# A graph-attention kernel on eight cores: the node list moved ahead of the last own group, the third gather first, and the own scores' diagonals moved to ScalarE

## The chip, the cores and the metric

The kernel runs on all 8 cores of one Trainium2 chip. Every core computes 512 of the 4096 output rows and the cores do not exchange anything. The metric is the device time in microseconds of the slowest core; the kernel before has a median of 153.89 us over 3 runs (153.2 to 159.63).

## The reference

The input is a feature matrix x of 4096 nodes by 128 features and a symmetric 0/1 adjacency matrix of 4096 by 4096, whose diagonal is one and in which few other entries are. Two graph layers follow each other, each with a residual and a layer norm:

```python
# layer 0: mean over the neighbours, then a linear map
a = (adj == 1); deg = a.sum(1)
x = layernorm(x + ((a @ x) / deg) @ W0.T + b0)
# layer 1: graph attention
Wh = x @ W1; f1 = Wh @ a1; f2 = Wh @ a2
e = leaky_relu(f1[:, None] + f2[None, :], 0.2)
e = where(adj > 0, e, -9e15)
x = layernorm(x + elu(softmax(e, axis=1) @ Wh))
```

## The kernel before, in words

**Who needs what.** A core's 512 own rows need layer 1's attention over their neighbours, and for each neighbour the whole of layer 0, so its full adjacency row. Only nodes that are a neighbour of some own row matter, some 1,400 of the 3,584 others. The kernel finds them on the chip, lists them, and gathers their rows from HBM in chunks of 128 nodes. Each record has the node's 512 entries towards the own rows, its 128 features and its 4096 adjacency entries; a gather has two parts, `rec_first` (the first 2,688 words of a record) and `rec_rest` (the other 2,048).

**The own part** (until about 50 us). SyncE's queue loads xt (the features, four transfers) and then `own_t` in eight groups `OWN_ORDER`, through five slots that share one buffer, `arena`, with the gathered records. TensorE projects x through W0 into `xparts`. For each own group, VectorE makes a 0/1 copy (`own_binary`, L895) and with ScalarE finds which nodes are reached (`find_reached`); TensorE's `own_group(i)` accumulates 16 matmuls (L652). The last group's copy is made by ScalarE (`own_binary_end`, L510 and L513). The list of reached nodes comes out of four steps: `flag_nodes` on VectorE, `number_slots` on TensorE (a prefix sum, L661 to L663), `place_nodes` on VectorE (one-hot tables, L925 to L949), `list_nodes` on TensorE (28 small matmuls, L671), and `index_nodes` on VectorE (L957, L959), which raises `index_ready`. This is done once early for two of the groups, which gives the two early chunks (`early_index`), and once for all.

**The gathers.** GpSimd issues them. `first_gathers` issues chunks 0 and 1 from the early list when that list is full enough, waits for the whole list, and then issues chunks 2, 3 and 4. These three lie in `arena`, on top of the loaded own groups, so it first waits for the own copies (`own01_ready`, `own01_end_ready`), the projection (`xw_made`) and the own mask (`mask_ready`, L982). Later ones are issued in `round_of`: chunk r+5 when round r has been read. Each engine carries out its instructions in the order in which they are written.

**The rounds.** Each engine has a `round_of(r, ...)`, for r from 0 to 11 here, and then rounds without a new chunk. In round r VectorE makes the 0/1 copy of chunk r in two halves (`binary`, L1027 after `rec_first`, L1033 after `rec_rest`); TensorE transposes each half (`turn`, L731), ScalarE copies it from PSUM (`front`, L553), TensorE multiplies it with `xparts` (`aggregate`, 32 matmuls, L745). VectorE normalises earlier tiles (`chain_sums`, L999 to L1017), GpSimd computes the square-root inverse (L424), and TensorE turns and projects them in the middle of an `aggregate` (`chain_turn` L712, `chain_project` L718), at the places that `CHAIN_AT` gives, with ScalarE scaling (L534 to L545). From round 4 (`FIRST_SCORES`) on, ScalarE (`excess`, L562) and VectorE (`scores`, L1068) make the attention weights, and TensorE multiplies them with `whs` (`attend`, L763).

**The own scores.** The attention weights need f1 of the own rows along the free axis. In round 3 VectorE scales the identity by f1 (four instructions, L1091), TensorE multiplies it with ones after both turns of the round (L783), and ScalarE takes the exponential after both copies of the round (L573).

Of the kernel before, what the change touches and what calls it, by code (L numbers as in the profile page):

```python
# [39 lines left out]
NK = NT - OT  # L40
# [18 lines left out]
CHAIN_AT = ((1, 3), (5, 7))  # L59
EARLY = 2  # L60
# [34 lines left out]
def build(nc, xt, own_t, x_own, rec_first, rec_rest, w0t, b0, w1_all, out):  # L95
    ctx = ExitStack()
    with ctx:
# [290 lines left out]
        def _(pool):  # L388
# [39 lines left out]
            def first_gathers():  # L428
                pool.wait_ge(norm_consts, 2)
                pool.wait_ge(small_landed, 16)  # L430
                pool.wait_ge(b_rows_ready, 1)
                nc.gpsimd.tensor_tensor(xb_own[:], x_own_sb[:], b_rows[:].rearrange("p (t f) -> p t f", t=1).to_broadcast(
                    [P, OT, F]), ALU.add).then_inc(xb_own_ready, 1)
                pool.wait_ge(early_counted, 1)
                pool.wait_ge(index_ready, 1)
                n_early = pool.value_load(early_chunks[0:1, 0:1], min_val=0, max_val=EARLY_GROUPS * NB)
                for k in range(EARLY):
                    with pool.If(n_early > k):
                        pool.wait_ge(own_landed[(NQ - 3) % IN_SLOTS], 16 * ((NQ - 3) // IN_SLOTS + 1))
                        gather(k, early_index)  # L440
                pool.wait_ge(index_ready, 2)
                for k in range(EARLY):
                    with pool.If(n_early < k + 1):
                        gather(k)

                pool.wait_ge(own01_ready, NQ - 1)
                pool.wait_ge(own01_end_ready, 1)
                pool.wait_ge(xw_made, NQ)
                pool.wait_ge(mask_ready, OT)
                for k in range(EARLY, REC_SLOTS):  # L450
                    gather(k)
# [30 lines left out]
        def _(act):  # L482
# [63 lines left out]

            def front(k):

                for half, copied in enumerate((copied_first, copied_last)):
                    act.wait_ge(turned, 2 * k + 1 + half)  # L550
# [14 lines left out]
            def round_of(r, count, n):  # L565
                last = OT + count - 1
                for c in there(scores_of(r), count):
                    excess(c, pieces(c, last)[-1])
                if r < count:
                    front(r)  # L570
                if r == FIRST_SCORES - 1:
                    act.wait_ge(f1_rows_made, 1)
                    nc.scalar.activation(e1_rows[:], f1_rows_ps, ACT.Exp, scale=1 - ALPHA).then_inc(e1_rows_ready, 1)  # L573
# [56 lines left out]
        def _(pe):  # L630
# [44 lines left out]
            def own_part():  # L675
# [16 lines left out]
                for i in range(NQ - 1):  # L692
# [6 lines left out]
                    own_group(i)  # L699
                own_group(NQ - 1)  # L700
                list_nodes(1, NK, NK)
# [34 lines left out]
            def aggregate(k):  # L736

                chains = list(zip(chains_of(k), CHAIN_AT))
# [31 lines left out]
            def round_of(r, count, n):  # L770
                first = 0

                def attend_own():
                    for c in own_tiles(r):
                        attend(c, first, OT + count - 1)

                if r < count:
                    turn(r, attend_own)
                if r == FIRST_SCORES - 1:
# [4 lines left out]
                    mm.then_inc(f1_rows_made, 1)  # L784
                attended = [c for c in there(scores_of(r - 1), count) if c >= OT]
# [53 lines left out]
        def _(dve):  # L839
# [123 lines left out]
            def own_part():  # L963
# [16 lines left out]
                flag_nodes(1, NK)  # L980
                dve.wait_ge(own_landed[(NQ - 1) % IN_SLOTS], 16 * ((NQ - 1) // IN_SLOTS + 1))
# [3 lines left out]
                place_nodes(1, NK, NK)  # L985
# [99 lines left out]
            def round_of(r, count, n):  # L1085
                if r < count:
                    binary(r)
                if r == FIRST_SCORES - 1:
                    dve.wait_ge(wh_copied, OT)
                    for t in range(OT):  # L1090
                        nc.vector.tensor_scalar(f1_diag[:, t], ident[:], f1[:, t:t + 1], None, ALU.mult).then_inc(  # L1091
                            f1_diag_ready, 1)
# [161 lines left out]
```

## Time and profile before

| | |
|---|---|
| median of 3 runs | 153.89 us (153.2 to 159.63) |
| the profiled execution | 154.19 us |
| its longest span (core 3) | 152.4 us |
| its shortest span (core 5) | 146.6 us |
| span of core 3, DVE busy | 118.2 us (78%) |
| span of core 3, PE busy | 116.7 us (77%) |
| moved by core 3's DMA engines | 38.78 MB |

The profile is of one execution; the span of a core goes from its first to its last instruction. The profiled execution's time is 1.8 us over the longest span. PE is TensorE, PEld its weight loads, DVE is VectorE, ACT is ScalarE, POOL is GpSimd, SPq is SyncE's queue. Matmul and GpSimd durations are rough.

### The profile page before, as it was taken

What the parts mean: (1) busy time and instruction counts of PE and PEld (TensorE: products, weight loads), DVE (VectorE), ACT (ScalarE), POOL (GpSimd) and SP (SyncE); (2) the same over time, 40 slices, a digit from 0 to 9 for tenths busy, and PEclk for the clock granted to TensorE, in tenths of its full rate; (3) what the DMA queues carried; (4) which work ended last, traced back from release to release, by engine and by line L of the source; (5) the groups of instructions that cost most, each with busy time, mean ns of one, the idle gap of its engine ahead of it and who ended that gap; (6) DMA issues with size and microseconds to landing.
All of it is one profiled execution on the core that took longest, in us unless ns stands there. A gap on an engine that the chain in (4) does not pass through costs nothing.

```text
span 152.4 us, 2747 instructions; the slowest of 8 cores (146.6 to 152.4 us)
## 1 busy us (share of the span) xinstructions
PE 116.7 (77%) x905; PEld 101.1 (66%) x905; DVE 118.2 (78%) x302; ACT 69.8 (46%) x190; POOL 62.8 (41%) x68
## 2 busy tenths in 40 slices
PE   0092699888839299979299599999999899995700
PEld 0092599667628177868288487989988889984600
DVE  5149599899792799999673879969797989817792
ACT  3000499776660021565335555664264343645411
POOL 4000300018500678899886097985504033411011
PEclk9998558999986758999869789999999999999975
DMA  2999999999999859999999999999999950000001
GB/s 80 244 276 325 361 327 329 337 329 320 292 299 316 331 160 294 275 296 331 310 340 337 341 322 354 318 343 309 359 349 340 329 224 6 0 0 0 0 2 69
DMA packets 5928, 38.78 MB, mean 254 GB/s; under 512 B 845, under 2 KB 1358, under 8 KB 1998
## 3 DMA queue, kind: packets, MB, share of 16 engines
q0 software_dynamic: 3456, 27.32, 54.5%
q1 hardware_dynamic: 2160, 10.95, 22.4%
q10 hardware_dynamic: 290, 0.26, 0.5%
q8 instruction: 9, 0.15, 0.4%
q14 instruction: 13, 0.11, 0.3%
HBM read 40.04 MB, written 0.26 MB: 264 GB/s over the span
## 4 chain that ended last, share of the span: by engine, by line
DMA 31%; PE 21%; POOL 17%; issue 13%; DVE 9%; ACT 6%; SPq 1%; POOLq 1%; DVEq 0%; ACTq 0%
DMA arena<-rec_rest,index 17%; DMA arena<-xt 7%; POOL arena L414 6%; DMA arena<-own_t 6%; PE ps L745 6%; PE ps L638 4%; PE ps L652 3%; POOL xb L458 3%; PE ps L763 3%; POOL arena L416 3%; POOL early_rec L416 2%; PE ps L731 2%; ACT a L510 1%; ACT own L513 1%; PE ps L671 1%
## 5 line engine op out<-in xcount | busy, mean ns | idle before, releaser
L745 PE MATMUL ps<-xparts,a01t 128*128 128x257 f16 x384 | 52.4, 289 | 2.5 <-ACT a01t L553 2.3
L745 PEld LDWEIGHTS ps<-xparts,a01t 128*128 128x128 fp8e5 x384 | 39.4, 103 | 10.1 <-issue 3.2
L424 POOL TENSOR_TENSOR rstd<-vare,minus_half 128x1 f32<-128x1 f32 x16 | 19.6, 1226 | 32.1 <-DVE vare L1015 32.1
L553 ACT ACTIVATE a01t<-ps 128x512 f32<-128x512 f32 x24 | 13.8, 598 | 23.5 <-PE ps L731 23.3
L731 PE MATMUL ps<-ident,a 128*128 128x128 f32 x96 | 15.1, 292 | 6.7 <-DVE a L1033 4.3
L652 PE MATMUL ps<-xparts,own 128*128 128x257 f16 x128 | 16.9, 290 | 4.4 <-ACT own L513 2.7
L638 PE MATMUL ps<-w0t_sb,arena 128*128 128x128 f32 x64 | 12.8, 383 | 8.6 <-DMA arena<-xt 7.4
L638 PEld LDWEIGHTS ps<-w0t_sb,arena 128*128 128x128 f32 x64 | 12.2, 293 | 9.0 <-issue 8.9
L652 PEld LDWEIGHTS ps<-xparts,own 128*128 128x128 fp8e5 x128 | 12.7, 103 | 7.6 <-ACT own L513 3.0
L731 PEld LDWEIGHTS ps<-ident,a 128*128 128x128 f32 x96 | 11.5, 149 | 8.3 <-DVE a L1033 5.8
L414 POOL DMA_INDIRECT arena<-rec_first,index x6 | 11.1, 1848 | 11.5 <-issue 11.5
L503 ACT ACTIVATE a<-arena 128x512 int8<-128x512 int32 x21 | 13.0, 628 | 3.5 <-DMA arena<-own_t 3.5
L1033 DVE TENSOR_SCALAR a<-arena 128x2048 fp8e5<-128x2048 int32 x6 | 8.3, 1389 | 5.5 <-DMA arena<-rec_rest,index 5.5
L562 ACT ACTIVATE weights<-e_rows,e2s 128x512 f32<-128x512 f32 (+1 forms) x16 | 12.3, 802 | 0.2
L763 PE MATMUL ps<-whs,weights 128*128 128x129 f32 x96 | 12.1, 276 | 0.2 <-DVE weights L1080 0.2
L1068 DVE SCALAR_TENSOR_TENSOR weights<-weights,e2s,mask 128x512 f32<-128x512 f32 (+1 forms) x12 | 8.6, 740 | 4.1 <-ACT weights L562 4.0
L763 PEld LDWEIGHTS ps<-whs,weights 128*128 128x128 f32 x96 | 11.3, 192 | 0.4 <-DVE weights L1080 0.4
L534 ACT ACTIVATE x1t<-ps 128x128 f32<-128x128 f32 x16 | 4.4, 278 | 15.2 <-PE ps L712 14.5
L538 ACT ACTIVATE e2s<-ps,rstd 128x2 f32<-128x2 f32 x16 | 4.2, 263 | 13.7 <-PE ps L718 12.0
L414 POOL DMA_INDIRECT early_rec<-rec_first,early_index x2 | 3.3, 1630 | 17.0 <-DMA arena<-own_t 16.7
L862 DVE TENSOR_REDUCE x_top<-arena 128x1 f32<-128x1024 f32 x4 | 4.8, 1217 | 5.6 <-issue 5.4
L895 DVE TENSOR_SCALAR own<-arena 128x2048 int8<-128x2048 int32 x7 | 8.8, 1253 | 0.0
(138 smaller groups left out, 210.0 us busy)
## 6 DMA issues: line engine op xcount, KB each, us to landing
arena<-own_t SPq DMA_DIRECT2D x8, 1024.0 KB, 17.1
arena<-xt SPq DMA_DIRECT2D x4, 512.0 KB, 8.9
x_own_sb<-x_own SPq DMA_DIRECT2D x1, 256.0 KB, 10.5
w_all_sb<-w_all ACTq DMA_DIRECT2D x1, 129.0 KB, 4.2
out<-arena SPq DMA_DIRECT2D x1, 128.0 KB, 1.8
out<-arena ACTq DMA_DIRECT2D x1, 128.0 KB, 2.0
arena<-rec_first,index POOLq DMA_INDIRECT x6
arena<-rec_rest,index POOLq DMA_INDIRECT x6, 23.6
```

What stands on the lines that cost most here:

```text
L414: pool.indirect_dma_start(rec_in(k)[:, 0:REC_FIRST], None, rec_first[:, :], where, **bound).then_inc(rec_landed[s], 16)
L424: nc.gpsimd.tensor_tensor(rstd[:, c % OT:c % OT + 1], vare[:, c % OT:c % OT + 1], minus_half[:, 0:1], ALU.pow).then_inc(rstd_ready, 1)
L503: nc.scalar.activation(junk[:, b], own_in[:, i % IN_SLOTS, b], ACT.Relu, accum_out=reach[:, (q - 1) * NB + b:(q - 1) * NB + b + 1]).then_i ...
L553: nc.scalar.activation(a01t[:, k % 2, half * N // 8:(half + 1) * N // 8].bitcast(F32), ps[:, 2 + half, :], ACT.Copy).then_inc(copied, 1)
L562: nc.scalar.activation(weight[:, c % 2, cols], e1_rows[:, cols], ACT.Relu, bias=e2a_minus[:, c:c + 1], scale=e2[:, c:c + 1]).then_inc(weig ...
L638: mm = nc.tensor.matmul(ps[:, XW_BANK + q % XW_BANKS, b * F:(b + 1) * F], xt_sb[:, (q * NB + b) * P:(q * NB + b + 1) * P], w0t_sb[:], star ...
L652: mm = nc.tensor.matmul(ps[:, OWN_BANKS[c], 0:XW], own01[:, q * NB + b, c * P:(c + 1) * P].bitcast(F8), xparts[:, q * NB + b, :], start=(i ...
L731: mm = nc.tensor.transpose(ps[:, 2 + half, j * P:(j + 1) * P], words[:, j * P:(j + 1) * P], ident[:])
L745: mm = nc.tensor.matmul(ps[:, 4 + k % 2, 0:XW], a01t_tiles[:, k % 2, q, :, b], xparts[:, q * NB + b, :], start=(q == 0 and b == 0), stop=( ...
L763: mm = nc.tensor.matmul(att_ps(t), prob_of(c)[:, t * P:(t + 1) * P], whs[:, c, :], start=(c == first and t % ATT == 0), stop=(c == last), ...
L895: nc.vector.tensor_scalar(own01[:, q * NB:(q + 1) * NB, :].rearrange("p b i -> p (b i)"), own_in[:, i % IN_SLOTS].rearrange("p b i -> p (b ...
L1068: nc.vector.scalar_tensor_tensor(prob_of(c)[:, cols], weight[:, c % 2, cols], e2a[:, c:c + 1], mask[:, c, cols], ALU.add, ALU.mult).then_i ...
```

## The change

On TensorE `list_nodes(1, ...)` is written ahead of `own_group(NQ - 1)`. On VectorE `place_nodes(1, ...)` is written ahead of the own mask. On GpSimd chunk 2 is gathered ahead of the two conditional gathers of chunks 0 and 1. The four diagonals of f1 are made on ScalarE at the start of its round 3; TensorE multiplies them between the two turns of round 3; the exponential lies between ScalarE's two copies of round 3. In round 4 ScalarE copies the turned chunk ahead of the attention weights, and TensorE's chain of round 4 has the later pair of places.

```diff
+CHAIN_LATE = ((5, 7),)
...
                 pool.wait_ge(index_ready, 2)
-                for k in range(EARLY):
-                    with pool.If(n_early < k + 1):
-                        gather(k)
-
                 pool.wait_ge(own01_ready, NQ - 1)
                 pool.wait_ge(own01_end_ready, 1)
                 pool.wait_ge(xw_made, NQ)
                 pool.wait_ge(mask_ready, OT)
-                for k in range(EARLY, REC_SLOTS):
+                gather(EARLY)
+                for k in range(EARLY):
+                    with pool.If(n_early < k + 1):
+                        gather(k)
+                for k in range(EARLY + 1, REC_SLOTS):
                     gather(k)
...
+            def f1_part():
+                act.wait_ge(wh_copied, OT)
+                for t in range(OT):
+                    nc.scalar.activation(f1_diag[:, t], ident[:], ACT.Copy, scale=f1[:, t:t + 1]).then_inc(f1_diag_ready, 1)
+
+            def e1_part():
+                act.wait_ge(f1_rows_made, 1)
+                nc.scalar.activation(e1_rows[:], f1_rows_ps, ACT.Exp, scale=1 - ALPHA).then_inc(e1_rows_ready, 1)
+
             def front(k):
                 for half, copied in enumerate((copied_first, copied_last)):
+                    if k == FIRST_SCORES - 1 and half == 1:
+                        e1_part()
                     act.wait_ge(turned, 2 * k + 1 + half)
...
             def round_of(r, count, n):
                 last = OT + count - 1
+                if r == FIRST_SCORES - 1:
+                    f1_part()
+                if r == FIRST_SCORES and r < count:
+                    front(r)
                 for c in there(scores_of(r), count):
                     excess(c, pieces(c, last)[-1])
-                if r < count:
+                if r < count and r != FIRST_SCORES:
                     front(r)
-                if r == FIRST_SCORES - 1:
-                    act.wait_ge(f1_rows_made, 1)
-                    nc.scalar.activation(e1_rows[:], f1_rows_ps, ACT.Exp, scale=1 - ALPHA).then_inc(e1_rows_ready, 1)
+                elif r == FIRST_SCORES - 1:
+                    e1_part()
...
                     own_group(i)
+                list_nodes(1, NK, NK)
                 own_group(NQ - 1)
-                list_nodes(1, NK, NK)
...
-                chains = list(zip(chains_of(k), CHAIN_AT))
+                chains = list(zip(chains_of(k), CHAIN_LATE if k == FIRST_SCORES else CHAIN_AT))
...
+                def between():
+                    if r == FIRST_SCORES - 1:
+                        make_f1_rows()
+                    for c in own_tiles(r):
+                        attend(c, first, OT + count - 1)
+
+                if r < count:
+                    turn(r, between)
+                elif r == FIRST_SCORES - 1:
+                    make_f1_rows()
...
                 flag_nodes(1, NK)
+                place_nodes(1, NK, NK)
                 dve.wait_ge(own_landed[(NQ - 1) % IN_SLOTS], 16 * ((NQ - 1) // IN_SLOTS + 1))
                 nc.vector.tensor_scalar(mask[:, 0:OT, :] ... ALU.is_gt, saturate=False).then_inc(mask_ready, OT)
-                place_nodes(1, NK, NK)
                 index_nodes(1, NK)
...
-                if r == FIRST_SCORES - 1:
-                    dve.wait_ge(wh_copied, OT)
-                    for t in range(OT):
-                        nc.vector.tensor_scalar(f1_diag[:, t], ident[:], f1[:, t:t + 1], None, ALU.mult).then_inc(
-                            f1_diag_ready, 1)
```

`make_f1_rows` holds the two waits and four matmuls that stood after `turn` before.

## Rows read from the trace of the kernel before

**Rows 1.** The page of core 3: DMA busy tenths in 40 slices; the chain by engine.

```profile
DMA  2999999999999859999999999999999950000001
DMA 31%; PE 21%; POOL 17%; issue 13%; DVE 9%; ACT 6%; SPq 1%; POOLq 1%; DVEq 0%; ACTq 0%
```

**Rows 2.** Spans and mean granted TensorE clock of the cores.

```profile
core 2: 148.9 us, clock 0.902
core 3: 152.4 us, clock 0.893
core 4: 152.2 us, clock 0.925
...
core 7: 150.1 us, clock 0.902
```

**Rows 3.** Stretches of core 3: length, busy by engine, then clock, DMA share, GB/s.

```profile
52.00:54.00 2.00, 1.58 (x7) 1.18 (x8) 1.97 (x6) 0.60 (x1) 1.73 (x2) 0.50 0.50 210
54.00:56.00 2.00, 2.00 (x11) 1.45 (x10) 1.86 (x9) 0.60 (x1) 1.60 (x2) 0.50 0.40 92
...
50.00:60.00 10.00, 7.72 (x42) 5.89 (x43) 9.14 (x24) 1.19 (x2) 7.70 (x5) 0.66 0.76 250
60.00:70.00 10.00, 8.97 (x77) 7.58 (x76) 9.48 (x32) 5.55 (x21) 8.96 (x11) 1.00 1.00 296
100.00:110.00 10.00, 10.00 (x92) 9.37 (x91) 8.28 (x17) 4.12 (x12) 6.54 (x6) 1.00 0.99 332
```

**Rows 4.** The same stretch of core 2.

```profile
50.00:60.00 10.00, 9.09 (x60) 7.29 (x61) 9.58 (x30) 2.52 (x5) 8.45 (x8) 0.76 0.93 351
```

**Rows 5.** The same stretch and the next of core 7.

```profile
50.00:60.00 10.00, 9.75 (x61) 7.65 (x62) 9.46 (x33) 1.96 (x4) 8.45 (x10) 0.71 1.00 336
60.00:70.00 10.00, 8.64 (x74) 7.20 (x71) 8.44 (x24) 6.25 (x28) 9.07 (x11) 1.00 1.00 326
```

**Rows 6.** VectorE's timeline on core 3, from the own mask to round 0.

```profile
40.38 1.23 DVE L982 TENSOR_SCALAR mask<-arena 128x2048 fp8e5<-128x2048 int32 x1 [0.81 <-DMA arena<-own_t]
41.53 0.18 DVE L925 TENSOR_TENSOR slot<-ps,far 128x28 int32<-128x28 f32 x1
...
43.51 3.31 DVE L949 TENSOR_TENSOR weights<-a01t,slot_parts 128x896 f16<-128x896 f16 x4
49.58 0.18 DVE L957 SCALAR_TENSOR_TENSOR index<-ps,beyond 128x23 uint32<-128x23 f32 x1 [2.75 <-PE ps L671]
```

**Rows 7.** TensorE's timeline on core 3, same stretch, and round 0's aggregate.

```profile
39.69 0.16 PE L663 MATMUL ps<-flag_cum,ones 128*128 128x1 f16 x1
...
44.40 3.41 PE L652 MATMUL ps<-xparts,own 128*128 128x257 f16 x16 [2.72 <-ACT own L513]
47.60 1.94 PE L671 MATMUL ps<-weights 128*128 128x28 f16 x28
...
54.30 5.68 PE L745 MATMUL ps<-xparts,a01t 128*128 128x257 f16 x32
```

**Rows 8.** GpSimd's timeline on core 3: the issue of chunk 2.

```profile
51.06 2.40 POOL L414 DMA_INDIRECT arena<-rec_first,index  x1 [10.75 <-issue]
```

**Rows 9.** VectorE's timeline on core 3: second halves of rounds 3 and 10.

```profile
73.91 1.23 DVE L1033 TENSOR_SCALAR a<-arena 128x2048 fp8e5<-128x2048 int32 x1 [1.58 <-DMA arena<-rec_rest,index]
...
124.33 1.23 DVE L1033 TENSOR_SCALAR a<-early_rec 128x2048 fp8e5<-128x2048 int32 x1 [0.66 <-DMA early_rec<-rec_rest,index]
```

**Rows 10.** VectorE's timeline on core 2: second half of round 10.

```profile
121.06 1.23 DVE L1033 TENSOR_SCALAR a<-early_rec 128x2048 fp8e5<-128x2048 int32 x1 [1.12 <-DMA early_rec<-rec_rest,index]
```

**Rows 11.** TensorE's timeline on core 3, the f1 rows, and the start of rounds 4's and 5's aggregate.

```profile
75.98 2.07 PE L783 MATMUL ps<-x_own_sb,ones 128*128 128x128 f32 x8
...
85.57 1.85 PE L745 MATMUL ps<-xparts,a01t 128*128 128x257 f16 x8 [1.96 <-ACT a01t L553]
...
92.50 1.06 PE L745 MATMUL ps<-xparts,a01t 128*128 128x257 f16 x8 [0.34 <-ACT a01t L553]
```

**Rows 12.** ScalarE's timeline on core 3: the last 128x128 scaled copy of round 2.

```profile
72.80 0.37 ACT L543 ACTIVATE whs<-ps,rstd 128x128 f32<-128x128 f32 x1
```

More of the change, by code:

```diff
@@ L771, in round_of, with make_f1_rows @@
                 first = 0
[L773 to L778, printed above, removed]
-                if r == FIRST_SCORES - 1:
+                def make_f1_rows():
                     pe.wait_ge(f1_diag_ready, OT)
@@ L1087, in round_of @@
                     binary(r)
-                if r == FIRST_SCORES - 1:
-                    dve.wait_ge(wh_copied, OT)
-                    for t in range(OT):
-                        nc.vector.tensor_scalar(f1_diag[:, t], ident[:], f1[:, t:t + 1], None, ALU.mult).then_inc(
-                            f1_diag_ready, 1)
                 for c in there(scores_of(r), count):
```

## The prediction

> **What bounds the kernel now.** I read the page first. The chain that ended last is led by DMA, and the DMA row stands at 9 from the first microseconds to slice 32, with one dip to 8, 5, 9 around 50 to 57 us [rows 1]. From some 58 us to the last gather the 16 DMA engines are full. Then the spans of the cores [rows 2]: cores 3 and 4 are the slowest at 152.4 and 152.2 us, core 2 has 148.9, core 7 150.1. The time of the run is that of the slowest core, so the question is what cores 3 and 4 have that the others have not. The stretches tell it: on core 3 the DMA share falls to 0.50 and 0.40 in 52 to 56 us, and over 50 to 60 us it moved 250 GB/s where its full rate, in 100 to 110 us, is 332 [rows 3]. Core 2 moved 351 in the same stretch [rows 4] and core 7 336 [rows 5]. Core 3's DMA engines had run out of work: the two early chunks were in and the third was not yet asked for.
>
> Why so late? VectorE's timeline [rows 6] shows the own mask at 40.38, which waits 0.81 for the last own group, and behind it in the same queue the placing of the listed nodes, 41.53 to 46.82. TensorE had its numbers ready at 39.85, and it can only list the nodes behind the last own group, which waits 2.72 for ScalarE's copy and ends at 47.81 [rows 7]. The list ends at about 49.5, the index is made at 49.58 to 49.83 [rows 6], and the third gather is issued at 51.06, in 2.40 us [rows 8].
>
> Behind the gathers the rest follows their landing. In rounds 3 and 10 (and in 4, 7, 8 and 9 likewise) VectorE waits for the second part of the record, 1.58 and 0.66 us [rows 9], and core 3 ends 28.1 us after the last of these waits (152.4 - 124.33). Core 2 has the same at 121.06 and ends 27.8 us later (148.9 - 121.06) [rows 2, 10]. Two cores that differ by 3.3 us at this landing differ by 3.5 at the end: an end is a landing plus 28.
>
> **The change part by part, on core 3.**
>
> *Placing ahead of the mask, listing ahead of the last own group.* Placing starts at about 39.9 instead of 41.53: it takes 46.82 - 41.53 = 5.3 us, so it ends at 45.2. TensorE is idle from 41.7 to 44.4 and can list group by group behind VectorE; of 28 matmuls in 1.94 us seven remain, 0.5 us [rows 7], so the list ends at about 45.7. The mask goes in between, 45.2 to 46.4 [1.23 in rows 6], and the index at 46.4 to 46.6. That is 3.2 us sooner. The last own group starts at 45.7 in place of 44.40, lasts 3.4, and ends at 49.1 instead of 47.8: 1.3 later. Who waits for it? The own sums on VectorE, which stood at 53.26 behind the binary copies of round 0; they come forward to about 50, so this costs nothing, with 0.9 us of cover.
>
> *The gather.* GpSimd waits for the index and for the own mask; both are there at 46.6, and ScalarE's last own copy at 44.4. It was issued 1.2 us behind the index (51.06 - 49.83), so its issue moves from 51.06 to 47.8. Moving it past the two conditional gathers of chunks 0 and 1 saves two branches, 0.05 us each; where both chunks were gathered early, as here, nothing else changes, and the branches fall to chunk 3, which has chunk 2's transfer to hide them. At 332 GB/s the 210 in 52 to 54 us are 1.3 us of work, and the 92 in 54 to 56 are 0.55: the early chunks last to 53.3, and chunk 2 flows from about 55.45 [rows 3], 4.4 us after the start of its issue. Now it flows from 52.2 if it can. The gap closes. What it is worth: (332 - 250) GB/s x 10 us = 0.82 MB, which at 332 GB/s is 2.5 us [rows 3]. By the gap alone it would be 55.45 - 53.3 = 2.15 us. I take 2.5, since bytes are what a landing waits for, and keep 2.15.
>
> *Diagonals on ScalarE.* Four scaled copies of 128x128, the shape of the one that takes 0.37 [rows 12]; in a row they start about 0.3 apart, so 1.3 us, against 0.87 on VectorE. They start when the fourth own tile is done, 73.17 before. ScalarE was idle there. Ahead of them nothing waits; behind them is the first copy of round 3, which nobody needs before the second turn is made.
>
> *Rows between the turns of round 3.* TensorE's 2.07 us [rows 11] move from behind the second turn, where they held `aggregate`, into the wait for the landing (1.58 us on VectorE [rows 9]). The exponential is 0.60 on ScalarE and stands ahead of the second copy; that one is only needed 2 us into the `aggregate`. Worth 2.1 us of TensorE and 0.9 of VectorE.
>
> *Copies ahead of weights in round 4.* TensorE stood idle for 1.96 us before 85.57 and then ran at half clock: 8 matmuls in 1.85 against 1.06 in round 5 [rows 11]. Worth 2.0 us and up to 2 x 0.8 of clock. The weights come later by the two copies, 1.1 us, but nothing of ScalarE stood waiting then, and VectorE waited for them anyway. The chain of round 4 at the late places gives ScalarE that time.
>
> *The sum.* TensorE would be 3 + 2.1 + 2.0 us earlier by round 5, over 5 us in all, if the records were there. They are 2.5 earlier. So TensorE's parts are worth nothing beyond the cover that they give: without them TensorE, which runs nearly without idle time from 91 us on, would keep up with 2.5 only just. The end follows the landing: 152.4 - 2.5 = 149.9 for core 3. Core 4 has the wider gap and comes below that.
>
> Then the others. Core 2 used core 3's gap: 351 against 332 is 0.19 MB, 0.6 us that it gives back [rows 3, 4], and ends at 149.5. Core 7 has no gap (336, [rows 5]) and keeps its landing; TensorE's parts can give it up to about 1 us of its 150.1. The slowest core then is at 149.9 to 150.1. With the 1.8 us that the profiled execution has over its span that is 151.8; the median of the runs shown lies 0.3 below the profiled one, so 151.5, and I say **151.4 us**, 1.6% less.
>
> The pair effect has a rule. The Trainium skill says on its page HBM Reference, under Specifications, that the two cores of a pair share the bandwidth of one HBM, some 716 GB/s, and that a core alone streams more than half of it. Core 2's 351 against core 3's 250 in the gap [rows 3, 4] agrees in direction; by 716 the gap of the pair would be (716 - 601) x 10 us, 1.2 MB or 1.6 us for each of the two.
>
> **Rivals.**
>
> *More: the cores with a gap catch up wholly.* In 60 to 70 us core 3 moved less than core 7 (296 against 326 GB/s [rows 3, 5]), perhaps an aftermath of the gap. If that goes as well, it is 0.3 MB or 0.9 us more: core 3 at 149.0, and the slowest is then whoever is left, about 149.3. Time 150.7. For it: the low rate shows on all the pairs that had a gap. Against: core 7 needs TensorE's parts to come below 150.
>
> *Less: the gap only shrinks, or the slowest core is another one.* The mask now stands ahead of the index; with the transfers 4.4 us behind the issue there is 1.1 us of cover only (53.3 - 52.2), and half of the gap, 1.1 us, would be left if the index came 2.2 later. A core without a gap gains no landing, and core 7 stays at 150.1 if its last stretch isn't tied to round 3 and 4. Time 152.2 to 153.3, about 152.8.
>
> *Nothing: the listing is held by something else.* If TensorE's list still ends behind ScalarE's last own copy, the index comes at 48.9 and the gain is under 1 us, which the spread between cores covers: 153.6.
>
> *Slower: TensorE's clock.* Here the granted clock is 0.50 in 52 to 56 us [rows 3] and round 0's 32 matmuls take 5.68 us, against some 3.6 at the full clock, four groups of eight that each take 1.06 less what they overlap [rows 7, 11]. The list is 28 tiny matmuls spread over 3 us, and the last own group behind it starts from a cold engine. If the half clock then lasts through rounds 0 to 5, that is six times 2.1 = 12.6 us against some 4.5 now (round 0, and parts of rounds 3 and 4), 8 us more. It decides from where it eats TensorE's 5 us: the end would come 8 - 5 = 3 us later than now, and with the 1.8 and the 0.3 of above that is 156.9. Against it: half clock appears only behind idle stretches, and the change removes three of these. The Trainium skill (TensorE: Matmul & The Clock Gate, Part 1) has the same rule, that idleness throttles and activity releases; rounds 5 to 11 at 1.00 agree.
>
> **How the numbers follow.** Forecast 0.52, more 0.18, less 0.17, nothing 0.08, slower 0.05. The forecast's own range is 150.6 to 152.4: 2.15 or 2.5 us, and 0.7 us of spread of the slowest core either way. The 8 in 10 range takes in more and most of less: 149.9 to 153.3. Over 2% faster is under 150.8; 2% is about what a measurement of this kernel tells from no change. It has 0.14 of more and 0.16 of the forecast's lower part, 0.30. Over 2% slower is the last case and a crumb, 0.05. The rest is 0.65.
>
> **What would show it.** Right: on the slow cores no DMA share under 0.9 in 48 to 60 us; the index at 46 to 47 us; round 3's L783 between two groups of turns, with idle time on VectorE for the landing in rounds 3 to 10 that is longer than before, since VectorE and TensorE wait more; no `aggregate` that waits for ScalarE in round 4; the clock at 1.00 from 60 us on. The last landing and the end on core 3 both 2.5 us earlier. Wrong: a landing as late as before with the gap closed (then the rate fell and the pair is the bound), TensorE without idle time in rounds 7 to 10 (then TensorE is the bound), or a DMA gap of over 1 us that is left.

## The result

The changed kernel takes 152.4 us at the median of 20 runs (151.15 to 153.94); the kernel before, run beside it, takes 154.23 us (153.2 to 159.63). The ratio is 0.9867, with a 95% interval of 0.9837 to 0.9896: 1.3% faster, and clear of noise. Ratios and mean spans leave out the executions in which one half of the chip was disturbed. The changed kernel's profiled execution is its fastest, 151.15 us, with spans of 147.0 to 149.4 us; over 17 executions the slowest core has 150.5 us on average and the eight cores 148.9. So the profile below stands some 1 us on the lucky side.

The gap of the DMA engines first. These are the stretches 50 to 60 and 60 to 70 us of core 3 after (length, busy by engine, clock, DMA share, GB/s), to be read against [rows 3]:

```profile
50.00:60.00 10.00, 8.66 (x76) 7.31 (x73) 9.52 (x32) 3.16 (x11) 8.45 (x10) 1.00 1.00 327
60.00:70.00 10.00, 6.71 (x53) 5.32 (x52) 9.22 (x25) 6.66 (x27) 9.49 (x10) 0.98 1.00 329
```

The share is 1.00 where it was 0.76 (250 GB/s), and the rate of the next ten microseconds rose from 296 to 329 as well. After the change all eight cores have a share of 0.99 or more in 50 to 60 us; before, five of them did not (core 1 had 0.70, core 2 0.93, core 3 0.76, core 4 0.58 and core 5 0.95). Averaged over the eight the rate was 304 and 304 GB/s in the two stretches and is 329 and 329. The clock of core 3 is at 1.00 and 0.98 in the two; in the first it was 0.66.

VectorE and TensorE on core 3 after, which answer to [rows 6] and [rows 7]:

```profile
38.97 0.19 DVE L945 TENSOR_TENSOR slot<-ps,far 128x28 int32<-128x28 f32 x1 [0.32 <-PE ps L678]
...
40.96 3.39 DVE L969 TENSOR_TENSOR weights<-a01t,slot_parts 128x896 f16<-128x896 f16 x4
44.20 1.22 DVE L1003 TENSOR_SCALAR mask<-arena 128x2048 fp8e5<-128x2048 int32 x1
45.33 0.17 DVE L977 SCALAR_TENSOR_TENSOR index<-ps,beyond 128x23 uint32<-128x23 f32 x1
45.41 0.15 DVE L979 TENSOR_SCALAR index<-ps 128x5 uint32<-128x5 f32 x1
```

```profile
43.59 0.64 PE L686 MATMUL ps<-weights 128*128 128x28 f16 x7 [0.22 <-DVE weights L969]
44.41 0.64 PE L686 MATMUL ps<-weights 128*128 128x28 f16 x7 [0.19 <-DVE weights L969]
44.88 2.81 PE L667 MATMUL ps<-xparts,own 128*128 128x257 f16 x16
```

The list runs in four bursts of seven matmuls behind VectorE and ends at 45.05, while VectorE makes the mask, which ends at 45.42; the index comes right behind it. From the first placing instruction to the index it is 6.4 us (45.41 - 38.97); it was 8.1 (49.68 - 41.53), and the start no longer waits for the last own group. The index comes at 44.7 to 46.9 us on the eight cores, where it came at 46.1 to 50.5.

The rounds on core 6, the slowest of this profile, which answer to [rows 9]:

```profile
76.43 1.23 DVE L1053 TENSOR_SCALAR a<-arena 128x2048 fp8e5<-128x2048 int32 x1 [0.72 <-DMA arena<-rec_rest,index]
81.58 1.45 DVE L1088 SCALAR_TENSOR_TENSOR own<-weights,e2s,mask 128x512 f32<-128x512 f32 x2 [3.93 <-ACT weights L574]
...
86.32 1.22 DVE L1053 TENSOR_SCALAR a<-early_rec 128x2048 fp8e5<-128x2048 int32 x1
```

VectorE waits 3.93 us for ScalarE's weights in round 4. On core 3 before it was half as much:

```profile
84.37 1.45 DVE L1068 SCALAR_TENSOR_TENSOR own<-weights,e2s,mask 128x512 f32<-128x512 f32 x2 [1.97 <-ACT weights L562]
```

The longer wait was not in the prediction, and the experiments come back to it. TensorE on core 0 in rounds 3 to 5, to be read against [rows 11]:

```profile
71.34 1.36 PE L792 MATMUL ps<-x_own_sb,ones 128*128 128x128 f32 x8 [1.75 <-ACT x_own_sb L551]
72.49 1.06 PE L746 MATMUL ps<-ident,a 128*128 128x128 f32 x4
...
80.28 2.86 PE L760 MATMUL ps<-xparts,a01t 128*128 128x257 f16 x24 [0.56 <-ACT a01t L565]
...
85.93 0.66 PE L746 MATMUL ps<-ident,a 128*128 128x128 f32 x4 [1.56 <-DVE a L1047]
87.46 0.66 PE L746 MATMUL ps<-ident,a 128*128 128x128 f32 x4 [0.88 <-DVE a L1053]
```

The rows between the turns wait for ScalarE's diagonals. The wait for the copies in round 4 is 0.56 us, here and on core 3, where it was 1.96 before; TensorE then waits 1.56 and 0.88 for VectorE in round 5.

The second half of round 10 starts at 119.05 to 121.51 us on the eight cores; before it was 118.73 to 124.33. On average it came 1.3 us sooner (121.5 to 120.2), on core 3 5.2 us:

```profile
119.15 1.23 DVE L1053 TENSOR_SCALAR a<-early_rec 128x2048 fp8e5<-128x2048 int32 x1 [0.90 <-DMA early_rec<-rec_rest,index]
```

The late cores have come to where the others were.

### The profile page after: what moved, and what is told of

The parts are those of the page before. It is cut to its first block, busy times and chain, and to the rows that moved or that the text cites. A ratio compares the mean times of both kernels' runs of the same rounds, so it can differ in the third digit from the quotient of the medians.

```text
span 149.4 us, 2747 instructions; the slowest of 8 cores (147.0 to 149.4 us)
## 1 busy us (share of the span) xinstructions
PE 115.2 (77%) x905; PEld 100.7 (67%) x905; DVE 116.9 (78%) x298; ACT 71.3 (48%) x194; POOL 64.0 (43%) x68
## 4 chain that ended last, share of the span: by engine, by line
DMA 34%; DVE 22%; PE 21%; issue 12%; POOL 6%; ACT 2%; POOLq 0%; DVEq 0%; SPq 0%; ACTq 0%
DMA arena<-rec_rest,index 17%; DMA arena<-rec_first,index 13%; PE ps L760 6%; PE ps L778 5%; PE ps L653 4%; DMA arena<-xt 4%; POOL arena L415 3%; DVE own L915 3%; DVE weights L969 3%; DVE x_top L882 3%; POOL arena L417 2%; PE ps L746 2%; DVE reach L922 2%; DVE xparts L908 1%; PE ps L667 1%
## 5 line engine op out<-in xcount | busy, mean ns | idle before, releaser
L760 PE MATMUL ps<-xparts,a01t 128*128 128x257 f16 x384 | 49.5, 278 | 0.6 <-ACT a01t L565 0.6
L760 PEld LDWEIGHTS ps<-xparts,a01t 128*128 128x128 fp8e5 x384 | 38.1, 100 | 6.3 <-issue 0.8
L425 POOL TENSOR_TENSOR rstd<-vare,minus_half 128x1 f32<-128x1 f32 x16 | 21.8, 1429 | 29.6 <-DVE vare L1035 29.6
L653 PE MATMUL ps<-w0t_sb,arena 128*128 128x128 f32 x64 | 13.5, 398 | 8.5 <-DMA arena<-xt 7.4
L653 PEld LDWEIGHTS ps<-w0t_sb,arena 128*128 128x128 f32 x64 | 12.8, 306 | 8.9 <-issue 8.8
L746 PEld LDWEIGHTS ps<-ident,a 128*128 128x128 f32 x96 | 10.9, 143 | 9.0 <-DVE a L1053 5.5
L778 PE MATMUL ps<-whs,weights 128*128 128x129 f32 x96 | 13.5, 299 | 0.0
L778 PEld LDWEIGHTS ps<-whs,weights 128*128 128x128 f32 x96 | 12.9, 214 | 0.0
L1053 DVE TENSOR_SCALAR a<-arena 128x2048 fp8e5<-128x2048 int32 x6 | 7.7, 1285 | 4.1 <-DMA arena<-rec_rest,index 4.1
L415 POOL DMA_INDIRECT early_rec<-rec_first,early_index x2 | 2.7, 1362 | 17.1 <-DMA arena<-own_t 16.8
L1047 DVE TENSOR_SCALAR a<-arena 128x2048 fp8e5<-128x2048 int32 x6 | 7.6, 1273 | 1.5 <-DMA arena<-rec_first,index 1.4
```

What stands on the lines that cost most here:

```text
L415: pool.indirect_dma_start(rec_in(k)[:, 0:REC_FIRST], None, rec_first[:, :], where, **bound).then_inc(rec_landed[s], 16)
L425: nc.gpsimd.tensor_tensor(rstd[:, c % OT:c % OT + 1], vare[:, c % OT:c % OT + 1], minus_half[:, 0:1], ALU.pow).then_inc(rstd_ready, 1)
L653: mm = nc.tensor.matmul(ps[:, XW_BANK + q % XW_BANKS, b * F:(b + 1) * F], xt_sb[:, (q * NB + b) * P:(q * NB + b + 1) * P], w0t_sb[:], star ...
L746: mm = nc.tensor.transpose(ps[:, 2 + half, j * P:(j + 1) * P], words[:, j * P:(j + 1) * P], ident[:])
L760: mm = nc.tensor.matmul(ps[:, 4 + k % 2, 0:XW], a01t_tiles[:, k % 2, q, :, b], xparts[:, q * NB + b, :], start=(q == 0 and b == 0), stop=( ...
L778: mm = nc.tensor.matmul(att_ps(t), prob_of(c)[:, t * P:(t + 1) * P], whs[:, c, :], start=(c == first and t % ATT == 0), stop=(c == last), ...
```

## The experiments

The theory to be tested (A): the time is set by when the records land, and the gain is the gap of the DMA engines that is closed by the earlier index. The main rival (B): it is TensorE's and ScalarE's saving in rounds 3 and 4.

### Each half alone

The own part's edits alone, on the kernel before:

```diff
+                list_nodes(1, NK, NK)
                 own_group(NQ - 1)
-                list_nodes(1, NK, NK)
...
+                place_nodes(1, NK, NK)
                 (own mask)
-                place_nodes(1, NK, NK)
...
+                gather(EARLY)
                 for k in range(EARLY):
                     with pool.If(n_early < k + 1):
                         gather(k)
```

> The kernel before with the own part's three edits only (list ahead of the last own group, placing ahead of the mask, chunk 2 first); the rounds are as before. Theory A (the gap of the DMA engines carried the gain): no stretch with a DMA share under 0.9 in 48 to 60 us on any core, time 0.986 to 0.990 of before. Theory B (TensorE's and ScalarE's edits in rounds 3 and 4 carried it): 0.996 or more, although the gap is closed.

Measured: 0.9868 (0.9787 to 0.9950), where A had it. The whole change has 0.9864 on the same chip (below).

The reverse, the changed kernel with the own part of before:

```diff
+                own_group(NQ - 1)
                 list_nodes(1, NK, NK)
-                own_group(NQ - 1)
...
(mask ahead of place_nodes, and the gathers in the order of before)
```

> The changed kernel with the own part as before; the edits of rounds 3 and 4 stay. Theory A: 0.997 to 1.001, the gap on some cores still there and the last landing where it was. Theory B: 0.985 to 0.991. If both halves need each other (TensorE would not keep up with the earlier landings), each alone gives under 0.5% and the two together 1.3%.

Measured: 0.9943 (0.9894 to 0.9991), outside both ranges. The interval holds a gain of 0.1 to 1.1%: in the kernel before, with its gap, the edits of the rounds are worth something, and less than the own part's. The gap is still there, on core 2 of this one (an execution of 155.56 us):

```profile
50.00:60.00 10.00, 7.33 (x38) 5.37 (x39) 9.00 (x24) 1.20 (x2) 7.59 (x5) 0.66 0.68 225
```

and on core 2 with the own part's edits alone it is not:

```profile
50.00:60.00 10.00, 8.06 (x68) 6.62 (x67) 9.51 (x33) 2.79 (x6) 8.41 (x9) 1.00 0.98 322
```

Averaged over cores and executions, the spans tell more than their maxima: 150.2 us before, 150.1 with the rounds' edits, 148.9 with the own part's, 148.9 with both. The mean core gains 1.3 us from the own part and 0.1 from the rounds. The rounds' edits did lower the slowest core, by 0.8 us (152.5 to 151.7), and why is not shown.

The yardstick, unchanged:

> The changed kernel itself, as the yardstick of this chip: 0.984 to 0.990 of before.

Measured: 0.9864 (0.9792 to 0.9937).

### The order of the gathers

```diff
-                gather(EARLY)
                 for k in range(EARLY):
                     with pool.If(n_early < k + 1):
                         gather(k)
+                (waits, then chunks 2, 3, 4, as before)
```

> The changed kernel with the order of the gathers of before (the two conditional ones ahead of chunk 2). Both early chunks are gathered early on every core, so only two branches move: equal to the changed kernel within 0.3%, the issue of chunk 2 some 0.1 us later behind the index, but with an issue gap of 1.2 us if the branches cost more than they seem.

Measured: 0.9884 (0.9811 to 0.9956), which does not differ from the yardstick. The trace is sharper. GpSimd on core 0, first in the changed kernel, then with the old order; the index instruction starts at 46.83 and 45.86:

```profile
47.64 2.74 POOL L415 DMA_INDIRECT arena<-rec_first,index  x1 [7.30 <-DVE index L979]
50.68 0.94 POOL L417 DMA_INDIRECT arena<-rec_rest,index  x1 [0.30 <-issue]
```

```profile
47.24 2.18 POOL L415 DMA_INDIRECT arena<-rec_first,index  x1 [7.40 <-issue]
49.73 0.94 POOL L417 DMA_INDIRECT arena<-rec_rest,index  x1 [0.30 <-issue]
```

The new order starts the issue 0.81 us behind the index in place of 1.38, but the issue lasts 2.74 in place of 2.18: the next one stands 3.85 and 3.87 us behind the index. What was saved ahead of the issue was spent in it. The other cores agree; on core 5 the issue is shorter in the old order (1.34, the next one 2.98 us behind the index).

### The gap put back

```diff
+                for i in range(10):
+                    pool.wait_ge(held, i)
+                    nc.gpsimd.iota(e1_rows[:, 0:P].bitcast(I32), [[1, P]], ...).then_inc(held, 1)
+                pool.wait_ge(held, 10)
                 gather(EARLY)
```

> The changed kernel in which GpSimd does ten small counts one after the other, some 0.3 us each, ahead of the issue of chunk 2, so that the issue comes about 3 us later with the early index and everything else kept. Theory A: the gap of the DMA engines is back, on every core and not on some, its landings are 1.5 to 2.5 us later and the time is 0.997 to 1.005 of before. Rival (the gain came from the rounds' earlier start on VectorE and TensorE, not from the transfers): 0.985 to 0.990, as the changed kernel.

Measured: 1.0074 (1.0035 to 1.0112), slower than the kernel before although the index, the mask and all of the rounds are those of the changed kernel. It overshot the expected 1.005; the ten counts take 4.95 us and not 3. GpSimd on core 3, and the core's stretch of 50 to 60 us:

```profile
46.54 4.95 POOL L449 IOTA e_rows<- 128x128 int32 x10 [6.75 <-DVE index L983]
51.76 0.94 POOL L415 DMA_INDIRECT arena<-rec_first,index  x1 [0.27 <-POOL e_rows L449]
52.96 1.78 POOL L417 DMA_INDIRECT arena<-rec_rest,index  x1 [0.27 <-issue]
```

```profile
50.00:60.00 10.00, 8.58 (x74) 7.24 (x75) 9.27 (x34) 2.07 (x4) 8.07 (x11) 1.00 0.68 212
```

Averaged over the cores the rates are 267 and 299 GB/s in 50 to 60 and 60 to 70 us, against 329 and 329: (62 + 30) x 10 us = 0.92 MB, which at 332 GB/s is 2.8 us. The second half of round 10 starts 2.8 us later on average (122.9 against 120.2), and the mean span is 151.2 against 148.9 us, 2.3 more. Against what was expected the gap isn't on every core: the share in 50 to 60 us is 0.68 to 0.87 on six and 0.94 and 0.91 on cores 0 and 2. Rival B falls as the cause of the gain: VectorE starts round 0 at 46.96 us on core 3 here and at 46.09 in the changed kernel, the rounds have all their edits, and the time went with the bytes.

### Shorter records

Half of the second part of every record is left out, in the changed kernel, in the kernel before, and in the one with the own part's edits alone (shortened here; `rec_rest` itself is cut to the same half):

```diff
-                pool.indirect_dma_start(rec_in(k)[:, REC_FIRST:REC], None, rec_rest[:, :], where, **bound)
+                pool.indirect_dma_start(rec_in(k)[:, REC_FIRST:REC_FIRST + HALF // 2], None, rec_rest[:, :], where, **bound)
...
-                nc.vector.tensor_scalar(a01[:, k % 2, HALF:N].bitcast(F8), adj[:, HALF:N], 1.0, -1.0, ...
+                nc.vector.tensor_scalar(a01[:, k % 2, HALF:N].bitcast(F8), adj[:, 0:HALF], 1.0, -1.0, ...
```

> The changed kernel with half of the second part of each record left out (1,024 of its 2,048 words are gathered; VectorE's second half reads the first part again), so that each chunk moves 0.52 MB less of 2.42, some 1.6 us; what is computed in layer 0 is not the reference's. If the landing of the records bounds the changed kernel to its end: 3 us or more off, 0.96 to 0.97 of before, until TensorE's own pace is the bound. If TensorE bounds it already: within 0.5% of the changed kernel.

Measured: 0.9669 (0.9613 to 0.9724). The landing bounds the changed kernel, but there are only 3 us behind it before something else does: the cut took some 16 us of transfers out (ten chunks at the 1.6 us worked out above) and 3 us came off.

> The same cut of the records in the kernel before. With landings out of the way the order of rounds 3 and 4 is worth what it is worth for TensorE: if that is the 4 us that its timeline suggests (2.1 of the rows and 2.0 of the wait for the copies), this one is 2% or more slower than the changed kernel with the same cut. If VectorE's chain or the own part takes over, they differ by 1% or less.

Measured: 0.9832 (0.9781 to 0.9884), 1.7% slower than the changed kernel with the cut, between the two cases. It doesn't tell the rounds' edits from the own part's; the next one does.

> The own part's three edits alone, with half of the second part of each record left out (layer 0 is then not the reference's). With the records out of the way the rounds' edits can show: if they save TensorE's 4 us, this is 2% or more slower than the changed kernel with the same cut (0.967 of before), near 0.983. If VectorE paces the rounds (5.8 us a round from round 5 on in both cut kernels): within 0.5% of 0.967.

Measured: 0.9649 (0.9583 to 0.9716); the kernel before, run beside it, took 156.17 us. So even with shorter records the edits of the rounds give nothing beyond the own part's. In rounds 5 to 8 VectorE sets the pace. Core 5 of the last one, second halves of rounds 5 and 6, then of round 8 and what follows it:

```profile
82.80 1.22 DVE L1033 TENSOR_SCALAR a<-early_rec 128x2048 fp8e5<-128x2048 int32 x1
...
88.62 1.22 DVE L1033 TENSOR_SCALAR a<-early_rec 128x2048 fp8e5<-128x2048 int32 x1
...
100.27 1.22 DVE L1033 TENSOR_SCALAR a<-arena 128x2048 fp8e5<-128x2048 int32 x1
103.46 1.45 DVE L1068 SCALAR_TENSOR_TENSOR weights<-weights,e2s,mask 128x512 f32<-128x512 f32 x2 [1.97 <-ACT weights L562]
```

It is 5.8 us a round, with no wait for a record. From there on VectorE waits for ScalarE's weights (1.97 us here, 0.78 and 1.33 in the next two rounds), and what bounds the cut kernels to their end isn't settled. One cost of the rounds' edits does show once the records come sooner: in round 4 of the changed kernel with the cut VectorE waits 4.2 us for the weights on average, against 1.5 with the own part's edits alone.

### Round 4 as it was

```diff
-                if r == FIRST_SCORES and r < count:
-                    front(r)
...
-                chains = list(zip(chains_of(k), CHAIN_LATE if k == FIRST_SCORES else CHAIN_AT))
+                chains = list(zip(chains_of(k), CHAIN_AT))
```

> The changed kernel with round 4 as before: weights ahead of the copies, and the chain of round 4 at the early places. The trace of the changed kernel has VectorE idle for 3.9 us ahead of the scores of round 4 (2.0 before) and TensorE waiting 1.6 and 0.9 us for VectorE in round 5. If the order of round 4 only moves the wait from TensorE to VectorE: the second half of round 5 on VectorE is 1 us or more earlier than in the changed kernel (84.5 to 86.7), TensorE waits for the copies in round 4 again, and the time is that of the changed kernel within 0.3%, since the records set the end. If the copies ahead are worth their 2 us: 0.5 to 1% slower than the changed kernel.

Measured: 0.9923 (0.9860 to 0.9986), 0.6% above the changed kernel's 0.9867, so the number is on the side of copies that are worth something. But it overlaps what the changed kernel has, 0.9837 to 0.9896, and the kernel before took 156.17 us beside it, so whether the order of round 4 is worth anything stays open. The expected time of round 5 was missed, 83.9 to 87.7 us; this run's records of round 4 landed some 2 us later. From the second half of round 4 to that of round 5 the order shows. Core 0, first with round 4 as it was, then the changed kernel:

```profile
79.36 1.23 DVE L1051 TENSOR_SCALAR a<-arena 128x2048 fp8e5<-128x2048 int32 x1 [1.75 <-DMA arena<-rec_rest,index]
81.53 1.45 DVE L1086 SCALAR_TENSOR_TENSOR own<-weights,e2s,mask 128x512 f32<-128x512 f32 x2 [0.94 <-ACT weights L574]
...
86.32 1.23 DVE L1051 TENSOR_SCALAR a<-early_rec 128x2048 fp8e5<-128x2048 int32 x1
```

```profile
76.86 1.23 DVE L1053 TENSOR_SCALAR a<-arena 128x2048 fp8e5<-128x2048 int32 x1 [1.05 <-DMA arena<-rec_rest,index]
81.45 1.45 DVE L1088 SCALAR_TENSOR_TENSOR own<-weights,e2s,mask 128x512 f32<-128x512 f32 x2 [3.36 <-ACT weights L574]
...
86.19 1.22 DVE L1053 TENSOR_SCALAR a<-early_rec 128x2048 fp8e5<-128x2048 int32 x1
```

It is 7.0 us against 9.3 here; over the eight cores 7.5 against 8.9, and VectorE's wait for the weights is 0.9 against 2.8. TensorE's wait for the copies is 1.42 us on core 0 against 0.56. The order moves a wait from TensorE to VectorE, and a longer one. In the changed kernel every core waits for its records again by round 7 (0.5 to 1.7 us), which can hide a later VectorE.

### The tail's clock

A smaller matter lies behind the last landing. The last 24 matmuls of the attention run at half clock on some cores, after 1.4 and 0.37 us of idle time. TensorE in the changed kernel, core 6 and then core 3:

```profile
135.45 0.33 PE L727 MATMUL ps<-ident,y 128*128 128x128 f32 x1 [1.40 <-DVE y L1037]
136.15 0.49 PE L733 MATMUL ps<-w_all_sb,x1t 128*128 128x131 f32 x2 [0.37 <-ACT x1t L535]
136.48 4.48 PE L778 MATMUL ps<-whs,weights 128*128 128x129 f32 x24
```

```profile
135.26 1.95 PE L778 MATMUL ps<-whs,weights 128*128 128x129 f32 x16
137.37 1.16 PE L778 MATMUL ps<-whs,weights 128*128 128x129 f32 x8 [0.16 <-DVE weights L1100]
```

4.48 us against 3.27. Cores 0, 6 and 7 of eight have it in this profile. Their ends come 29.0 to 29.5 us behind the second half of round 10, those of the other five 27.8 to 28.0, so the 28 of the prediction is one of two values. To take the idle time away:

```diff
+                    if r == count + 1:
+                        for _ in range(12):
+                            nc.tensor.matmul(ps[:, 2, 0:HW], zeros16[:, 0:P], zeros16[:], start=True, stop=True)
                     for c in there(chains_of(r), count):
                         chain_turn(c)
```

> The changed kernel with twelve matmuls of zeros (257 columns, some 0.11 us each at the full clock) in TensorE's idle 1.4 us ahead of the last chain, which on some cores is followed by the last 24 matmuls at half clock (4.48 us on core 6, 1.95 and 1.16 on core 3). If the idle time is what brings the half clock: no core has it, and the slowest core is 0.5 to 1.2 us earlier, 0.979 to 0.984 of before. Rival (the clock falls whatever runs there, or the zeros delay the chain): 0.986 to 0.992.

Measured: 0.9923 (0.9877 to 0.9969), on the rival's side and just above its range, but not by its mechanism: all eight tails ran at the full clock. What was lost lies at the other end of the program. TensorE on core 4, 6 to 15 us:

```profile
6.16 1.83 PE L653 MATMUL ps<-w0t_sb,arena 128*128 128x128 f32 x7 [6.16 <-DMA arena<-xt]
12.54 2.08 PE L653 MATMUL ps<-w0t_sb,arena 128*128 128x128 f32 x9 [4.55 <-issue]
```

and the changed kernel's:

```profile
6.43 3.75 PE L653 MATMUL ps<-w0t_sb,arena 128*128 128x128 f32 x16 [6.43 <-DMA arena<-xt]
```

TensorE stands for 4.55 us in the middle of the projection, waiting for nothing that the profile shows, and on all eight cores (2.6 to 4.6 us). No core of the changed kernel does. What follows is later too: VectorE's first work on `xparts` after it starts at 19.98 us on core 4 in place of 17.99, and the index comes at 46.6 to 47.9 us in place of 44.7 to 46.9. The twelve matmuls are written out once for each possible number of chunks, so the program grew by far more than what is executed, and its queue of instructions moved 10 packets in place of 9 (page of warm_tail, queue 8):

```profile
q8 instruction: 10, 0.16, 0.5%
```

A single matmul, in the usual path only, does the same for the tail:

```diff
+                    if r == count + 1 and count == LEAST:
+                        nc.tensor.matmul(ps[:, 2, :], ones[:], e1_rows[:], start=True, stop=True)
```

> The changed kernel with one f32 matmul of 512 columns on data at hand, whose result nobody reads, in TensorE's idle 1.4 us ahead of the last chain, in the usual path only. The run with twelve matmuls had the full clock in all eight tails, but its TensorE stood for 4.55 us at 8 us without a wait, and its index came 1.5 us later. If the longer program caused that pause: here the index comes as in the changed kernel (44.7 to 46.8 us), no tail has its last 24 matmuls over 3.3 us, and the time is 0.979 to 0.985 of before. Rival (the pause is of chance, or any work in the tail is bad): 0.986 to 0.992.

Measured: 0.9839 (0.9775 to 0.9902), in the expected range. No pause, the index at 44.9 to 47.1 us, and all eight tails at the full clock, in an execution of 156.78 us. It is the lowest ratio of a kernel that does the whole work. TensorE on core 4:

```profile
137.23 1.02 PE L808 MATMUL ps<-e_rows,ones 128*128 128x512 f32 x2
138.78 0.33 PE L727 MATMUL ps<-ident,y 128*128 128x128 f32 x1 [0.54 <-DVE y L1039]
```

It is not shown to be faster than the changed kernel (0.9867): the intervals overlap. With the rounds as before:

> The own part's three edits and the same one matmul, with the rounds as before. If the edits of rounds 3 and 4 are worth nothing, as the run with the own part alone says: within 0.3% of the run above. If they matter once the tail is regular: 0.5% or more slower than it.

Measured: 0.9883 (0.9822 to 0.9944), 0.4% above the one before it, between the two cases, and not told apart from it. Its eight tails are at the full clock as well. Together all 24 tails of three kernels with work in the idle time ran at the full clock. Without it 34 of 88 did not, in eleven profiles: 3 of 8 in the changed kernel, 1 with the own part alone, 5 with the gap put back, but none in the changed kernel with the shorter records. So eight such tails in one profile can be chance; 24 in three hardly are.

## Why the prediction was right, and where it was not

**The time.** 151.4 us was forecast, 1.6% off; 152.4 and 1.3% came out, inside the range of 149.9 to 153.3. The sign and the mechanism hold; a few steps in it do not.

**The index.** 3.2 us sooner on core 3 was the working, and it is 4.3 there (49.68 to 45.41), of which some 1.0 is this execution's earlier own part (VectorE's last own copy starts at 36.77 in place of 37.76). The list in bursts, the mask ahead of the index and the last own group hidden are as worked out. On the average core the index came 2.0 us sooner.

**The gap.** Closed on all cores, as forecast (but for core 0 at 0.84 in 48 to 50 us, no share is under 0.9 in stretches of 2 us), and putting it back cost 2.1% against the changed kernel. The term itself was 2.5 us for core 3, and the landing and the end there were to come 2.5 us sooner. In the profiles they came 5.2 and 5.4 us sooner (124.33 to 119.15, 152.4 to 147.0), which one execution of each kernel can't split into the change and chance. For the average core it is 25 GB/s in each of two stretches, 0.5 MB, 1.5 us, against 1.3 to 1.4 us of mean span that came off. The rates of 60 to 70 us were the rival "more" in the prediction: the bytes came (296 to 329 GB/s on core 3), its time of 150.7 did not.

**The slowest core: the step that was mis-sized.** The working took core 3 from 152.4 to 149.9 and let nobody else be slower than 150.1. The slowest core averages 150.5 us over 17 executions, and it is core 5 in five of them, 0 and 3 in four each, 1 in two, and 2 and 4 in one each (the lower number where two are level). The time before was the slowest core's too (152.5 on average over 13 executions, with cores 0 to 4, 6 and 7 in turn). Now the cores land within 2.5 us of each other, where it was 5.6, and what still sets one apart is only known in part: the half clock of the tail is 1.2 us of it. So 2.0 us and not 2.5 came off the slowest core. A profile of one execution had been read as if its slow core were always that one.

**The base.** The forecast was taken against the median of three runs, 153.89; over 20 it is 154.23. That is 0.3 of the 1.0 us between forecast and result.

**Branches at 0.05 us each.** They were costed at nothing. The start of the issue did move, by 0.57 us, and the issue became 0.56 longer, which comes to the nothing that was forecast, by another way.

**Diagonals on ScalarE, rows between the turns: a step that failed.** Four diagonals take 1.28 us, against 1.3 worked out, and nothing waits ahead of them. But TensorE waits for them, 1.75 us on core 0, and so the rows don't fall into the wait for the landing. VectorE's second half of round 3 was there first:

```profile
69.39 1.21 DVE L1053 TENSOR_SCALAR a<-arena 128x2048 fp8e5<-128x2048 int32 x1
```

It ends at 70.60, and the second turn starts at 72.49, behind the rows. All eight cores hold the turn back like this, by 0.8 to 2.6 us. The 2.1 us that this part was to be worth for TensorE were largely not there; the sum doesn't notice, since it had counted them as nothing but cover.

**Copies ahead of weights: a step that failed.** "VectorE waited for them anyway" made the later weights cost nothing. VectorE's wait rose from 1.4 to 2.8 us on average, and round 5 comes 8.9 us behind round 4 in place of 7.7. TensorE's 2.0 us turned into 1.56 and 0.88 of waiting for VectorE. No run shows harm from it at the end: with and without the rounds' edits the time is the same.

**TensorE's saving as cover.** The prediction gave the rounds' edits no time of their own, which holds once the gap is closed (0.9868 without them, 0.9864 with). It doesn't quite hold in the kernel before, where they gave 0.1 to 1.1%. That TensorE would keep up only just without them is not borne out: the mean span is 148.9 us either way.

**The pair of cores.** Core 2 lost its high rate (351 to 330 GB/s in 50 to 60 us) when core 3's gap closed, and its landing of round 10 came 0.45 us later, against 0.6 worked out; core 0 lost its own rate (377 to 309). In the kernel before, core 0 moved 419 GB/s in 52 to 53 us while core 1 moved 25. By the Trainium skill (HBM Reference, Specifications) two cores share the bandwidth of one HBM; with that the trace agrees. But with both cores of a pair at a share of 0.99 to 1.01 the pairs moved 636 to 671 GB/s in that stretch, not the 716 of the same section, and the measurement decides. By the 657 of cores 2 and 3 their gap was (657 - 601) x 10 us, 0.56 MB, half of what the prediction has by 716.

**The clock.** The slower rival did not come: the clock in 50 to 60 us went from 0.66 to 1.00 on core 3 and from 0.77 to 0.92 on core 0, and its lowest on any core is 0.83, where it was 0.62.

## What to carry to other kernels

Where the DMA engines are full but for one hole, look for what the first transfer behind the hole waits for: here two instructions that needed a late operand stood, in two in-order queues, ahead of work that did not need it. Moving such an instruction was worth the hole in bytes (1.5 us worked out and 1.3 to 1.4 measured, on the average core). What TensorE saved behind it gave nothing once the hole was closed, since it waits for the same bytes. Before moving work into a wait, check that its own operand is there before the wait ends. For the time of many cores read every core, and let the slowest be another one after the change.

## What the runs showed of the hardware

- A longer program can cost time where it isn't longer: with twelve matmuls more in each of many paths TensorE stood for 2.6 to 4.6 us at 8 to 12.7 us of the span, on eight cores of eight, ahead of a matmul that had all that it waits for. That this is the loading of code is argued from the one packet more, not shown by itself.
- 1.4 us and 0.37 us without matmuls, one behind the other, are followed by the half clock on some cores and not on others, in the same execution (34 of 88 tails, 0 to 5 of the eight in one profile); with 0.84 or 1.02 us of matmuls in the first of the two none of 24 was. Which core has it was not to be told ahead.
- An issue of an indirect DMA does not have one length: for chunk 2's first part 2.74 us when it is the first behind the waits, 2.18 with the skipped branches ahead of it, 2.40 with them in the kernel before, 0.94 behind ten other GpSimd instructions. With the first two it ends some 3.55 us behind the start of the index instruction all the same.
